# Moving the distance scaling of hyperbolic tiles 7 and 10 from VectorE to GpSimd

## What was changed

`distance` of tiles 7 and 10 goes to GpSimd; `add_root` and `shift` stay where they are. The assertion in TensorE's helper `also_evacuated` adds no instruction.

```diff
 CHOICE = {
     "add_root": [0, 0, 0, 0, 0, 0, 0, 0, 0, 0, 1, 0],
-    "distance": [0, 0, 0, 0, 0, 0, 0, 1, 0, 0, 1, 0],
+    "distance": [0, 0, 0, 0, 0, 0, 0, 0, 0, 0, 0, 0],
     "shift": [0, 0, 0, 0, 0, 0, 0, 0, 0, 0, 1, 1],
 }
...
             def also_evacuated(u, v):
+                assert UNIT_AT[v] < UNIT_AT[u]
                 if UNIT_AT[u] % 2 != UNIT_AT[v] % 2:
                     evacuated(e, v)
```

## What the kernel has to compute

```python
def _hyp_attn(q, k, v, curv):
    eps = 1e-06
    tq = jnp.sqrt(1.0 / curv + jnp.sum(q * q, axis=-1, keepdims=True))
    tk = jnp.sqrt(1.0 / curv + jnp.sum(k * k, axis=-1, keepdims=True))
    inner = jnp.einsum('bhtd,bhsd->bhts', q, k) - tq * jnp.swapaxes(tk, -1, -2)
    arg = jnp.maximum(-curv * inner, 1.0 + 1e-07)
    dis = jnp.sqrt(1.0 / curv) * jnp.arccosh(arg)
    scores = 1.0 / (eps + dis) + _causal_bias(...)
    return jnp.einsum('bhts,bhsd->bhtd', jax.nn.softmax(scores, axis=-1), v)

x = x + _layernorm(_L0_attn_ref(_layernorm(x), ...))
x = x + _layernorm(_L0_ffn_ref(_layernorm(x), W1, b1, W2, b2))
```

## Baseline

| what | before |
|---|---|
| median of 3 runs | 282.23 us |
| profiled execution, its own time | 281.55 us |
| its span (slowest of 8 cores) | 279.8 us |
| spans of cores 0 to 7 | 278.3, 279.6, 279.8, 269.2, 267.4, 278.0, 279.2, 267.5 us |
| busy VectorE (DVE) | 223.7 us (80%) |
| busy TensorE (PE) | 184.9 us (66%) |
| busy ScalarE (ACT) | 180.2 us (64%) |
| busy GpSimd (POOL) | 159.1 us (57%) |
| chain that ended last, DVE at L466 (`distance`) | 6% of the span |

### Its profile

One profiled execution on the slowest core, in us unless ns is written; L12 is line 12 of the kernel. 1 busy time (PEld: TensorE's weight loads), 2 busy tenths in 40 slices (PEclk: granted clock), 3 DMA queues, 4 the chain that ended last, 5 costly groups with the idle time before them and its releaser, 6 DMA issues.

```text
span 279.8 us, 3618 instructions; the slowest of 8 cores (267.4 to 279.8 us)
## 1 busy us (share of the span) xinstructions
PE 184.9 (66%) x1114; PEld 82.6 (30%) x1114; DVE 223.7 (80%) x431; ACT 180.2 (64%) x190; POOL 159.1 (57%) x137
## 2 busy tenths in 40 slices
PE   0385223787479989578768406969485839896883
PEld 0232110432143432142321202223123314263562
DVE  3767842789988899989998998897887796767765
ACT  8433530558599999758799407878393934996141
POOL 9855279069685995845636891233353775136322
PEclk9998555559579999959967755889897977999789
DMA  5031446441004000000000000000000000000011
GB/s 146 30 97 15 123 126 214 132 124 59 0 3 144 28 1 0 2 0 2 2 0 0 1 0 2 0 1 0 2 1 1 3 0 0 0 2 0 1 40 38
DMA packets 6356, 9.39 MB, mean 34 GB/s; under 512 B 886, under 2 KB 5342, under 8 KB 5762
## 3 DMA queue, kind: packets, MB, share of 16 engines
q1 hardware_dynamic: 6338, 9.16, 11.4%
HBM read 6.82 MB, written 2.24 MB: 32 GB/s over the span
## 4 chain that ended last, share of the span: by engine, by line
DVE 45%; PE 29%; issue 8%; DMA 7%; SPq 4%; ACT 3%; POOL 3%; POOLq 0%; DVEq 0%; ACTq 0%
DVE mx L1048 11%; DVE Rt L975 7%; DVE Rt L466 6%; PE psM L691 6%; PE psS L633 5%; PE psO L645 5%; DMA KA<-k_parts 4%; PE psM L620 3%; PE psM L664 2%; DVE xn L952 2%; DMA x<-x 2%; DVE Ut L968 2%; DVE mm L1095 2%; DVE early L968 2%; DVE mres L1099 2%
## 5 line engine op out<-in xcount | busy, mean ns | idle before, releaser
L799 ACT ACTIVATE Pt<-psS 128x1024 f32<-128x1024 f32 (+2 forms) x60 | 55.0, 935 | 24.2 <-PE psS L636 12.7
L1048 DVE TENSOR_REDUCE mx<-psM 128x1 f32<-128x512 f32 (+4 forms) x96 | 59.6, 652 | 8.5 <-PE psM L694 4.7
L691 PE MATMUL psM<-KA,QA 128*128 128x512 bf16 (+3 forms) x120 | 43.3, 394 | 26.0 <-DVE mx L1048 10.9
L473 POOL TENSOR_TENSOR Rt<-Rt,mB 128x2048 f32<-128x2048 f32 (+3 forms) x10 | 40.0, 4012 | 22.6 <-ACT Rt L820 15.7
L633 PE MATMUL psS<-QA,KA 128*128 128x512 bf16 (+3 forms) x144 | 43.2, 376 | 1.5 <-ACT Pt L799 1.4
L466 POOL TENSOR_SCALAR Rt<-Rt,rcv 128x512 f32<-128x512 f32 (+3 forms) x40 | 29.8, 745 | 22.1 <-ACT Rt L812 19.6
L645 PE MATMUL psO<-Pt,V 128*32 128x512 f32 (+3 forms) x288 | 33.3, 533 | 1.5 <-ACT Pt L799 0.7
L462 POOL TENSOR_TENSOR Rt<-Rt,early 128x2048 f32<-128x2048 f32 (+1 forms) x5 | 20.4, 4085 | 24.2 <-ACT Rt L808 24.2
L664 PE MATMUL psM<-QA,KA 128*128 128x512 bf16 (+3 forms) x48 | 17.1, 409 | 24.8 <-DVE mx L1048 15.0
L804 ACT ACTIVATE Rt<-Rt 128x2048 f32<-128x2048 f32 (+3 forms) x12 | 17.8, 1480 | 21.1 <-DVE Rt L975 21.1
L691 PEld LDWEIGHTS psM<-KA,QA 128*128 128x128 bf16 x120 | 12.7, 107 | 60.5 <-DVE mx L1048 31.9
(11 more groups left out here) (146 smaller groups left out, 361.2 us busy)
## 6 DMA issues: line engine op xcount, KB each, us to landing
QA<-q_parts SPq DMA_DIRECT2D x12, 192.0 KB
KA<-k_parts SPq DMA_DIRECT2D x12, 192.0 KB
q_parts<-sp SPq DMA_DIRECT2D x2, 384.0 KB, 6.9
k_parts<-sp SPq DMA_DIRECT2D x2, 384.0 KB, 7.5
x<-x SPq DMA_DIRECT2D x2, 256.0 KB, 3.9
w_sb<-w SPq DMA_DIRECT2D x2, 256.0 KB, 2.8
Rt<-consts SPq DMA_DIRECT2D x1, 384.0 KB, 5.6
out<-x SPq DMA_DIRECT2D x1, 256.0 KB, 2.3
```

The source lines that it names most:

```text
L473: engine.tensor_tensor(tile(k), tile(k), mB[:, :, t0 - HALF * c:t0 - HALF * c + w], ALU.subtract).then_inc(sub_done[place("shift", k)], 1)
L691: last = nc.tensor.matmul(o, queries(s, P * tb, P), KA[:, kh, s, 0:kn], start=True, stop=not diag, skip_group_check=True)
L799: nc.scalar.activation(Pt[:, n % PR, hr[0]:hr[1], 0:w], scores_of(i, hr[1] - hr[0], w), ACT.Exp).then_inc(s_free[i % 2], 1)
L1048: nc.vector.tensor_reduce(mx[:, kh, i0:i0 + ns, tb], misc(u)[:, 0:ns * kn].rearrange("p (s k) -> p s k", s=ns), AX.X, ALU.max).then_inc(fr ...
```

## On the chip

The kernel now needs 0.7% less time.

The kernel took 280.38 us (median of 7 runs, 279.41 to 281.44) against 282.23 us before: ratio 0.993, 95% interval 0.990 to 0.996. That is 0.7% faster, within the 1% on either side.

A forecast was written before the change was run, and what follows sets the result against it. The prediction took the five cores held at tile 7, with VectorE's scalings waiting out GpSimd's shifts, to set the time. ScalarE's 2.5 us earlier start plus about 1 us of catching-up gave about 3.5 us off: 278.8 us, range 275.5 to 282.8.

The forecast's parts named there:

- VectorE is either served at once or held through the shifts: Tile 7: VectorE's four scalings get operands at once (1.65 us, core 4) or wait out GpSimd's three shifts (14.33 us).
- the held cores set the time: Five cores held at tile 7 were said to set the kernel's time; core 4's span is 12.4 us shorter.
- When the scaling ends on GpSimd: Tile 7: behind two 4.6 us shifts, four heads at 0.69 us end near 167.2; ScalarE goes on 2.5 us earlier.
- The catching-up: After tile 7's wait: VectorE, free for about 4 us of maxima and copies, shortens it by perhaps another 1 us.
- Tile 10 costs and brings nothing: Tile 10: 2.17 us leaves VectorE, about 2 us comes to GpSimd, idle 8 us before; no net change, ScalarE being busy.
- The fast cores lose about 10 us and all become alike: Cores served at once at tile 7 were to lose about 10 us, making all eight cores alike.
- 3.5 us off the slowest cores: Sum for the slowest cores: 2.5 us from ScalarE's earlier start at tile 7 and perhaps 1 us from catching up.
- The way to the other side: Idling on for 10 us, slower scalings or shifts, a later VectorE pass held 4.5 us: 286 us; slower by over 1%, 0.13.

## Review

### Why the prediction was right or wrong

**The main cause, shown.** At tile 7 ScalarE waits for the scaling (`distance`, four instructions, one for each head), while GpSimd does shifts (subtracting a row maximum from other tiles, 4.5 us each). The kernel was 0.7% faster because on the cores that set its time this wait became 2.4 us shorter: 14.5 us from the first shift's start to ScalarE's going on before, 12.1 us after. Moving tile 7 alone gave the ratio 0.993 of the whole change, and tile 10 alone 0.999 (0.996 to 1.002). It was no more than 0.7% because the change replaced one wait by another nearly as long: two shifts of 4.5 us each in GpSimd's queue, instead of GpSimd's shifts shutting VectorE out. Both waits were avoidable. With the scaling put ahead of those shifts on GpSimd the kernel took 276.15 us, and with it left on VectorE, but always ahead of the shifts, 269.64 us.

**That VectorE is either served at once or held through the shifts, and that the held cores set the time: right.** The forecast read from two cores that the scalings either get through at once or wait until the shifts are over. With GpSimd made to wait until VectorE's scalings were done, all eight cores did it in 1.65 to 1.68 us, against 14.33 us on a held core before, and the time fell by 4.4%. In the kernel before a shift that met the scalings took 6.16 us, which is the shift's 4.51 us and the scalings' 1.65 us, one after the other. The Trainium skill, page "SBUF — State Buffer", section "Who interferes with whom", says that VectorE and GpSimd contend for one pair of ports, that it is locked for a whole instruction by the one that issues first, and that a `tensor_scalar` in a two-port mode, or a VectorE instruction with two SBUF inputs beside a GpSimd instruction that reads SBUF, contends so, a `tensor_reduce` not. The traces agree on what was held: the scalings (14.33 us) and `hv`, an early pass of tile 8 with two SBUF inputs (6.45 us); maxima took 0.69 us beside a shift. Who issued first can't be read from the starts, as the first shift's record is about 0.12 us ahead of the scalings' on held and on served cores alike.

**When the scaling ends on GpSimd: right to 0.1 us.** Forecast were two shifts and four heads at 0.69 us, 12.0 us after the first shift's start; measured on core 2 were 167.66 - 155.59 = 12.1 us. The four heads took 3.00 us instead of 2.76 us, and the two shifts with the step to the scaling 9.07 us instead of 9.2 us.

**The catching-up, about 1 us more: the right direction, somewhat too large.** A saving of 2.5 us in the wait and 1 us behind it was forecast, 3.5 us in all. By ScalarE's next step of tile 7 (its inverse), the held cores were 22.2 to 22.6 us behind the first shift's start before, and the eight cores 18.9 to 19.3 us after; on core 0 it is 176.89 - 154.70 = 22.2 us and 172.98 - 153.70 = 19.3 us. About 3.1 us were gained, 0.7 us of it behind the wait. Core 2 alone shows 22.6 and 18.9 us, a gain of 3.7 us, but by luck: its first shift began half a microsecond later against ScalarE's arccosh after the change, and measured from that arccosh's end its gain is 3.2 us too. Behind the inverse nothing was lost: to the end of the span it was 102.0 us before and 102.2 us after on core 2.

**Tile 10 costs and brings nothing: right.** Moved alone it gave the ratio 0.999, and its scaling took 2.15 us on GpSimd behind 7.64 us of idleness.

**The fast cores lose about 10 us and all become alike: right, a little too large.** From the first shift to the end of the span the three cores that were served at once in the profiled execution needed 112.3 to 112.5 us (267.4 - 154.97 = 112.4 us on core 4), the five held ones 123.6 to 125.2 us, and the eight cores after 120.2 to 122.5 us: the fast ones lost about 9 us, the held ones won about 3 us.

**The step that failed: "3.5 us off the slowest cores" was taken off the time whole.** The forecast was 278.8 us, a gain of 3.4 us, and faster by over 1% the likeliest; 1.85 us came, within 1%. The range, 275.5 to 282.8 us, held it. Two things stood between. The gain of a held core was a little smaller: the median of their spans fell from 279.7 us to 276.8 us when tile 7 alone was moved, 2.9 us. And the time is that of the slowest of eight, which fell less: in the same runs its median went only from 281.0 us to 279.7 us, 1.3 us. It stood 1.3 us above the median of the held group before, and 2.9 us above that of all cores after (1.8 us in the runs of the whole change: 278.6 us, where the median of 56 spans was 276.85 us). That the two falls differ is shown; why the slowest stands out more stays open. The number of cores in the late group, six on average before and eight after, explains little of it: drawn at random from the held spans before, the slowest of six has a median of 281.0 us and the slowest of eight 281.2 us, an estimate from those 96 spans. Another possibility, not tested, is that a core that comes late to tile 7 no longer escapes by being served at once. In the profiled executions the latest core to begin the shifts, at 156.94 us, was one served at once before (269.2 us); after, the latest, at 156.47 us, was the slowest of all (279.0 us), with a clock of 0.806, the lowest of the eight.

**The way to the other side: its first part happened, the others didn't here.** That way was that ScalarE and TensorE idle on, that scalings and shifts run slower beside VectorE's maxima, and that a later VectorE pass meets a shift that it missed before. ScalarE did idle on for 10.2 to 10.7 us on every core, and TensorE for 9.4 to 10.4 us. But the shifts kept their 4.5 us, and no later VectorE pass met a shift anew: tile 8's pass `hv` overlapped a shift in both kernels, with 3.6 to 4.3 us before and 3.6 to 4.4 us after. In the two kernels that shortened the wait one did: tile 8's pass was held for about 6.5 us on four cores with the scaling put ahead on GpSimd, and on one core with VectorE first.

### What to carry to other kernels

Where one instruction of VectorE takes several times as long as its twins, look at what GpSimd ran beside it, and compare the cores: two groups of spans can mean, as here, that an order falls out differently from core to core. Fix that order with a wait, the cheap pass first, before moving the work to the other engine; there it stands in a queue, which can be nearly as long as the wait that it left (12.1 us for 14.5 us here). And take a gain off the slowest of all cores, not off a typical one: here the typical held core gained 2.9 us and the slowest of all 1.3 us.

### What the runs showed of the hardware that wasn't expected

- Half a microsecond in the start of the first shift went with over 12 us. In the kernel before and with tile 10 alone moved, 16 cores in all, the scaling was held on the 12 cores on which its input (ScalarE's arccosh) was finished about 0.1 us after the first shift began (155.33 and 155.24 us on core 2), and was served at once on the 4 on which it was finished 0.4 us before (154.57 and 154.97 us on core 4). That this order is the cause was argued from these rows; the experiment fixed the order by a wait. What moves the shift by half a microsecond stays open.
- A held VectorE got one instruction in between two of GpSimd's: two scalings in 9.31 us and all four in 14.33 us beside three shifts of 4.5 us. A pass cut into four instructions was thus held three times. The other way round it was different: a shift that had to wait let all four scalings pass and took 6.16 us.
- The same scaling of four heads (128x2048) took 1.65 us on VectorE and 2.99 us on GpSimd, each without the other in its way.
